# Local attention with 128-deep products for scores and values, and the local maxima subtracted by VectorE

### What is the reference?

```python
x = x + attn_a(layernorm(x), Wq, Wk, Wv, Wo)          # causal over 256 tokens, rope
x = x + ffn(layernorm(x), w_gate, w_up, w_down)       # quantised to 4 bits in blocks of 16
x = x + attn_b(layernorm(x), w_qkv, ln_w, w_proj)     # windows of 32 tokens
x = x + ffn(layernorm(x), w_gate, w_up, w_down)

def attn_b(x, w_qkv, ln_w, w_proj):
    xg = x.reshape(Bx, ng, LS, Cx)                    # LS = 32
    qkv = jnp.einsum('bglc,cd->bgld', xg, w_qkv)
    q, k, v = jnp.split(qkv, 3, axis=-1)
    q = rmsnorm(q, ln_w)                              # over all 128 channels
    k = rmsnorm(k, ln_w)
    ...                                               # to 16 heads of 8
    att = jnp.einsum('bghqd,bghkd->bghqk', q, k) * scale
    att = jnp.where(causal, att, -jnp.finfo(att.dtype).max)
    att = jax.nn.softmax(att, axis=-1)
    y = jnp.einsum('bghqk,bghkd->bghqd', att, v)
    ...
    return jnp.einsum('btc,cd->btd', y, w_proj)
```

### What does the change do?

The projection of the values writes them with the keys of a window on the partitions and the heads of a group spread over four quarters of the partitions; ScalarE copies them four times with a mask per quarter, so that `Vd` holds a block-diagonal matrix for each window and group. Queries and keys are copied four times each with masks in the same way (`Qd`, `Kd`), so that one 128-deep product gives all scores of a window (`lb`, a bank for each half of the tokens). VectorE takes the maxima of one bank and adds their negatives on the way to `probl` in SBUF, where exp works in place. Four heads of a window take one product for their values. Queries are normalised before the transpose, and the layer norm of the local block applies its full factor. `TIMES` and `FFN_TURNS` have new orders for all stages, of which the start of `FFN_TURNS` is shown and the rest left out.

```diff
 FFN_TURNS = [
-    ("a", 0, "up"), ("a", 0, "down"), ("a", 1, "up"), ("a", 1, "down"),
-    ("a", 2, "up"), ("b", 0, "up"), ("a", 2, "down"), ("b", 1, "up"),
-    ("a", 3, "up"), ("b", 0, "down"), ("a", 3, "down"), ("b", 2, "up"),
-    ("a", 4, "up"), ("a", 4, "down"), ("a", 5, "up"), ("b", 1, "down"),
-    ("a", 5, "down"), ("b", 3, "up"), ("a", 6, "up"), ("b", 2, "down"),
+    ("a", 0, "up"), ("a", 0, "down"), ("a", 1, "up"), ("a", 2, "up"),
+    ("a", 1, "down"), ("b", 0, "up"), ("a", 2, "down"), ("a", 3, "up"),
+    ("b", 0, "down"), ("a", 3, "down"), ("a", 4, "up"), ("b", 1, "up"),
+    ("a", 4, "down"), ("b", 2, "up"), ("a", 5, "up"), ("b", 1, "down"),
+    ("b", 3, "up"), ("a", 5, "down"), ("a", 6, "up"), ("b", 2, "down"),
...
-        identf, hm = identhm[:, 0:P], identhm[:, P:P + 4]
+        identhm = sb("identhm", [P, P + 8])
+
+        identf, hm, quarter = identhm[:, 0:P], identhm[:, P:P + 4], identhm[:, P + 4:P + 8]
         half = sb("half", [P, 4])
...
+        shl = sb("shl", [P, T])
         rql = sb("rql", [P, 2, 4])
-        evl = sb("evl", [P, T])
         xnl = sb("xnl", [P, T, D])
         xnTl = sb("xnTl", [P, SEQ])
         sql = sb("sql", [P, 2 * T, D])
         ssl = sb("ssl", [P, 4])
         qkn = sb("qkn", [P, 2, T, D])
-        qTl = sb("qTl", [P, SEQ])
-        Kd = sb("Kd", [P, 4, SEQ])
-        Vl = sb("Vl", [P, T, H, VL])
-        nmaxl = sb("nmaxl", [P, 32])
+
+        Kd = sb("Kd", [P, T * NWIN, GROUPS, LS])
+        Qd = sb("Qd", [P, T * NWIN, 4, LS])
+        Vd = sb("Vd", [P, T * NWIN, GROUPS, 4, VL])
+        nmaxl = sb("nmaxl", [P, T, NWIN * GROUPS])
         probl = sb("probl", [P, T, 4, P])
...
                 mm.then_inc(l.s_qkv_ps, 1)
-                for t in range(T):
-                    mm = pe.matmul(lb[:, 1, SEQ + t * D:SEQ + (t + 1) * D], xnTl[:, t * P:(t + 1) * P], wqkvb[:, 2 * D:3 * D], start=True, stop=True)
+
+                wv = wqkvb[:, 2 * D:3 * D].rearrange("p (g j d) -> p j g d", j=4, d=HD)
+                for w in range(T * NWIN):
+                    for j in range(4):
+                        mm = pe.matmul(lb[j * LS:(j + 1) * LS, 1, SEQ + w * LS:SEQ + (w + 1) * LS], xnTl[:, w * LS:(w + 1) * LS], wv[:, j, :, :],
+                                       start=True, stop=True, skip_group_check=True)
                 mm.then_inc(l.s_qkv_ps, 1)
...
-                pe.wait_ge(l_kd, b + 1)
-
-                for i in range(2):
-                    pe.matmul(lb[:, i, :], identb, mask_loc.unsqueeze(1).to_broadcast([P, 2, T * P]), start=True, stop=True, skip_group_check=True)
-                for gg in range(2):
-                    c0 = gg * T * P
-                    if gg:
-                        mm.then_inc(l_half, 1)
-                        yield
-                        pe.wait_ge(l_half, b + 1)
-                    for t in range(T):
-                        for n in range(NWIN):
-                            k0 = t * P + n * LS
-                            for i in range(2):
-                                g = 2 * gg + i
-                                rows = slice(32 * g, 32 * g + 32)
-                                mm = pe.matmul(lb[n * LS:(n + 1) * LS, i, c0 + t * P:c0 + (t + 1) * P], qTl[rows, k0:k0 + LS],
-                                               Kd[rows, :, k0:k0 + LS], start=False, stop=True, skip_group_check=True)
-                mm.then_inc(l.s_sc_ps, 1)
-                yield
-                pe.wait_ge(l.s_nmax, b + 1)
-                for i in range(2):
-                    mm = pe.matmul(lb[:, i, :], identf, nmaxl[:, 16 * i:16 * i + 16].unsqueeze(2).to_broadcast([P, 16, LS]),
-                                   start=False, stop=True, skip_group_check=True)
-                mm.then_inc(l_mx_ps, 1)
-                yield
+                pe.wait_ge(l_qd, b + 1)
+
                 for t in range(T):
                     if t:
                         yield
-                    else:
-                        pe.wait_ge(l.s_exp, T * (b + 1))
+                    pe.matmul(lb[:, t, :], identb, mask_loc.unsqueeze(1).to_broadcast([P, 2, T * P]), start=True, stop=True, skip_group_check=True)
+                    for n in range(NWIN):
+                        w = t * NWIN + n
+                        mm = pe.matmul(lb[:, t, n * P:(n + 1) * P], Qd[:, w, :, :].rearrange("p j q -> p (j q)"), Kd[:, w, :, :].rearrange("p g k -> p (g k)"),
+                                       start=False, stop=True, skip_group_check=True)
+                    mm.then_inc(l.s_sc_ps, 1)
+                for t in range(T):
+                    yield
                     pe.wait_ge(l_probT, T * b + t + 1)
-                    for c in range(H):
-                        h = 4 * (2 * (c // 4 % 2) + c // 8) + c % 4
+                    for g in range(GROUPS):
                         for n in range(NWIN):
-                            rows = slice(n * LS, (n + 1) * LS)
-                            mm = pe.matmul(lb[rows, 0, (t * H + h) * VL:(t * H + h + 1) * VL], probT[rows, t, c // 4, c % 4 * LS:(c % 4 + 1) * LS],
-                                           Vl[rows, t, h, :], start=True, stop=True, skip_group_check=True)
+                            mm = pe.matmul(lb[n * LS:(n + 1) * LS, t, g * 4 * VL:(g + 1) * 4 * VL], probT[:, t, n, g * LS:(g + 1) * LS],
+                                           Vd[:, t * NWIN + n, g, :, :].rearrange("p j e -> p (j e)"), start=True, stop=True, skip_group_check=True)
                 mm.then_inc(l.s_o_ps, 1)
...
-                act.wait_ge(lnw_loaded, 48)
-
-                act.activation(wqkvb[:, 2 * D:3 * D], wqkvb[:, 2 * D:3 * D], ACT.Copy, scale=-1.0)
...
-                centre(l, b, xnl, mvl)
+                act.wait_ge(l_sh, b + 1)
+                for t in range(T):
+                    ins = act.activation(xnl[:, t, :], xall[:, b, t, :], ACT.Identity, scale=rsl[:, 1, t:t + 1], bias=shl[:, t:t + 1])
+                ins.then_inc(l.s_xn, 1)
...
-                copy(qkn[:, 0, :, :], q4[:, :, 0, :]).then_inc(l_q, 1)
+                yield
+                act.wait_ge(l_rms, b + 1)
+                for t in range(T):
+                    ins = act.activation(qkn[:, 0, t, :], q4[:, t, 0, :], ACT.Copy, scale=rql[:, 1, t:t + 1])
+                ins.then_inc(l_q, 1)
                 yield
                 act.wait_ge(l.s_qkv_ps, 2 * b + 2)
-                act.wait_ge(l.s_rstd, 2 * b + 2)
-                for t in range(T):
-                    ins = act.activation(Vl[:, t, :, 0:HD], lb[:, 1, SEQ + t * D:SEQ + (t + 1) * D].rearrange("p (h d) -> p h d", h=H), ACT.Copy,
-                                         scale=rsl[:, 1, t:t + 1])
+                v = lb[:, 1, SEQ:2 * SEQ].rearrange("p (n d) -> p n d", d=HD)
+                for j in range(4):
+                    ins = act.activation(Vd[:, :, :, j, 0:HD].rearrange("p w g d -> p (w g) d"), v, ACT.Copy, scale=quarter[:, j:j + 1])
                 ins.then_inc(l.s_v, 1)
                 yield
                 act.wait_ge(l_qkT_ps, b + 1)
-                copy(qTl[:, :], lb[:, 1, 0:SEQ])
+                for g in range(GROUPS):
+                    act.activation(Kd[:, :, g, :], lb[:, 1, SEQ:2 * SEQ].rearrange("p (w k) -> p w k", k=LS), ACT.Copy, scale=quarter[:, g:g + 1])
                 for j in range(4):
-                    ins = act.activation(Kd[:, j, :], lb[:, 1, SEQ:2 * SEQ], ACT.Copy, scale=hm[:, j:j + 1])
-                ins.then_inc(l_kd, 1)
+                    ins = act.activation(Qd[:, :, j, :], lb[:, 1, 0:SEQ].rearrange("p (w q) -> p w q", q=LS), ACT.Copy, scale=hm[:, j:j + 1])
+                ins.then_inc(l_qd, 1)
                 yield
 
             def local2(b):
                 yield
-                act.wait_ge(l_mx_ps, b + 1)
-                s5 = lb[:, :, :].rearrange("p i (g t k) -> p (i g) t k", g=2, t=T)
                 for t in range(T):
                     if t:
                         yield
-                    act.activation(probl[:, t, :, :], s5[:, :, t, :], ACT.Exp, scale=rql[:, 1, t:t + 1]).then_inc(l.s_exp, 1)
+                    act.wait_ge(l_less, T * b + t + 1)
+                    act.activation(probl[:, t, :, :], probl[:, t, :, :], ACT.Exp).then_inc(l.s_exp, 1)
                 yield
...
-            pool.memset(Vl[:, :, :, HD:HD + 1], 1.0).then_inc(consts_set, 1)
+            pool.memset(Vd[:, :, :, :, :].rearrange("p w g j e -> p (w g j e)"), 0.0).then_inc(pool_chain, 1)
+            pool.wait_ge(pool_chain, RING + 1)
+            for j in range(4):
+                ins = pool.memset(Vd[j * LS:(j + 1) * LS, :, :, j, HD:VL].rearrange("p w g e -> p (w g) e"), 1.0)
+            ins.then_inc(consts_set, 1)
...
-                pool.tensor_tensor(evl[:, :], rsl[:, 0, :], eps[:, 1, 0:T], ALU.mult).then_inc(l_ev, 1)
                 yield
                 pool.wait_ge(l_ss, b + 1)
-                pool.wait_ge(l_ev, b + 1)
```

(376 more changed lines are left out.)

### What did one profiled run look like?

One profiled execution on the slowest core, in us unless ns is written; L12 is line 12 of the kernel. 1 busy time (PEld: TensorE's weight loads), 2 busy tenths in 40 slices (PEclk: granted clock), 3 DMA queues, 4 the chain that ended last, 5 costly groups with the idle time before them and its releaser, 6 DMA issues.

```text
span 437.8 us, 12067 instructions
## 1 busy us (share of the span) xinstructions
PE 356.9 (82%) x5005; PEld 236.8 (54%) x5005; DVE 272.3 (62%) x714; ACT 225.0 (51%) x583; POOL 149.6 (34%) x214
## 2 busy tenths in 40 slices
PE   3237799689798898989999999799999878878564
PEld 2124455456664675566566666566755645645333
DVE  2717207549678347867958956856866677654741
ACT  2310343264475348547647873578498476472421
POOL 4130124140451225136413540362460473332313
PEclk9755659599899958989999999779899999899665
DMA  6360062065000615001500150000000000000000
GB/s 180 95 126 0 4 146 72 19 141 86 4 3 3 146 40 108 1 7 36 106 10 18 46 97 4 3 1 3 18 1 1 15 3 1 15 12 3 13 13 12
DMA packets 33114, 17.67 MB, mean 40 GB/s; under 512 B 1874, under 2 KB 32914, under 8 KB 33060
## 3 DMA queue, kind: packets, MB, share of 16 engines
q1 hardware_dynamic: 32772, 16.78, 17.1%
q10 hardware_dynamic: 288, 0.13, 0.1%
HBM read 9.37 MB, written 7.34 MB: 38 GB/s over the span
## 4 chain that ended last, share of the span: by engine, by line
PE 53%; DVE 17%; ACT 12%; issue 7%; POOL 5%; DMA 3%; SPq 2%; DVEq 0%; POOLq 0%; ACTq 0%
PE fb L879 5%; DVE bmax L1371 4%; PE ffb L1011 4%; PE lb L960 4%; PE fb L797 3%; PE ffb L989 3%; PE ffb L993 3%; PE fb L836 3%; PE lb L946 3%; PE fb L867 3%; DMA Kf<-scr_f 3%; PE ffb L1005 2%; PE fb L838 2%; PE fb L869 2%; PE lb L780 2%
## 5 line engine op out<-in xcount | busy, mean ns | idle before, releaser
L1371 DVE TENSOR_REDUCE bmax<-fb 128x3 f32<-128x384 f32 x128 | 66.7, 548 | 27.9 <-PE fb L839 27.3
L1100 ACT ACTIVATE prob<-fb 128x384 f32<-128x384 f32 x128 | 59.5, 492 | 28.9 <-PE fb L870 28.3
L1270 POOL TENSOR_TENSOR fa__w<-fa__w,fa__c 128x704 f32<-128x704 f32 (+1 forms) x10 | 13.7, 1374 | 81.3 <-DVE fa__w L1500 81.3
L836 PE MATMUL fb<-Kf,Qf 48*128 48x256 bf16 x128 | 32.8, 301 | 10.4 <-DVE bmax L1371 4.9
L838 PE MATMUL fb<-maskb 64*128 64x256 bf16 x128 | 32.9, 301 | 0.0
L867 PE MATMUL fb<-Qf,Kf 51*128 51x256 bf16 x128 | 30.6, 298 | 1.2 <-ACT prob L1100 1.0
L879 PE MATMUL fb<-prob,Vf 128*32 128x128 f32 (+1 forms) x512 | 30.0, 356 | 1.1 <-ACT prob L1100 1.0
L869 PE MATMUL fb<-maskb 64*128 64x256 bf16 x128 | 30.3, 294 | 0.0
L960 PE MATMUL lb<-Vl,probT 32*32 32x9 f32 x2048 | 21.7, 175 | 7.0 <-issue 4.6
L836 PEld LDWEIGHTS fb<-Kf,Qf 48*128 48x128 bf16 x128 | 10.8, 95 | 27.9 <-DVE bmax L1371 16.5
L837 PE MATMUL fb<-Kf,Qf 48*128 48x128 bf16 x128 | 25.9, 235 | 0.0
(11 more groups left out here) (202 smaller groups left out, 939.4 us busy)
## 6 DMA issues: line engine op xcount, KB each, us to landing
scr_f<-partsf SPq DMA_DIRECT2D x16, 192.0 KB, 2.4
Qf<-scr_f SPq DMA_DIRECT2D x16, 192.0 KB, 3.8
Kf<-scr_f SPq DMA_DIRECT2D x16, 192.0 KB, 5.0
scr_f<-partsf SPq DMA_DIRECT2D x16, 128.0 KB, 1.9
xall<-in_L_attn_a_x_dram SPq DMA_DIRECT2D x8, 128.0 KB, 2.5
scr_f<-partsf SPq DMA_DIRECT2D x16, 64.0 KB, 1.6
out_dram<-xall SPq DMA_DIRECT2D x8, 128.0 KB, 1.8
ropet<-in_rope_dram SPq DMA_DIRECT2D x1, 512.0 KB, 3.7
```

What stands on the lines that cost most here:

```text
L836: pe.matmul(S[:, 128:384], Qf[k, g, 128:256], Kf[k, g, 0:256], start=True, stop=True, skip_group_check=True)
L1100: act.activation(prob[:, slot % 8, :], S[:, 0:384], ACT.Exp).then_inc(f.s_exp, 1)
L1270: pool.tensor_tensor(w.w[:, cols], w.w[:, cols], w.c[:, cols], ALU.subtract).then_inc(w.s_hdif, t1 - t0)
L1371: dve.tensor_reduce(bmax[:, h, 1:4], fb[:, h % 2, 0:384].rearrange("p (n k) -> p n k", k=P), AX.X, ALU.max).then_inc(bmax_done, 1)
```

### How long did it take before?

| | |
|---|---|
| median of 3 runs | 444.45 us (442.93 to 447.99) |
| the profiled execution | 439.61 us, span 437.8 us |
| mean granted clock of TensorE | 0.858 |
| TensorE busy (matmul) | 356.9 us, 82% of the span |
| VectorE busy | 272.3 us, 62% |
| ScalarE busy | 225.0 us, 51% |
| GpSimd busy | 149.6 us, 34% |
| chain that ended last | TensorE 53%, VectorE 17%, ScalarE 12%, issue 7% |

### What did the forecast say?

TensorE was taken to set the pace over the middle. From 444.45 us: 9 less for TensorE, 8 more for ScalarE and VectorE, 3 less in the last batch, 1.4 more at the start, 441.8; forecast 442, range 428 to 455.

### Did it help?

The edit saved 5.0% of the run time.

The changed kernel takes 420.09 us (median of 4 runs, 419.36 to 420.45). The kernel before, run beside it, takes 443.69 us (median of 4, 439.26 to 447.99). The ratio is 0.950, with a 95% interval from 0.942 to 0.957: 23.6 us less. Some runs of a kernel fall in a slow state, over 1.5% above its fastest; the ratios go by the fast runs alone, the medians by all.

The account below looks back on a forecast made before the run.

Parts of the forecast that it names:

- TensorE sets the pace over the middle, and work added to the other engines is not free: From 200 to 240 us TensorE is busy 38.45 of 40 us; engines wait for each other in short turns.
- TensorE's value products lose about 0.9 us per batch: Windowed attention's values: 256 records of 9 columns, 2.7 us, become 64 of 36, probably 1.8 us per batch.
- The value projection: Windowed attention on TensorE: from 4 records to 64 small ones, about 1.0 us more per batch.
- The maxima's product is 1.9 us, the scores gain 0.8 us: TensorE per batch: four maxima records of 1.88 us go; scores become 16 full-size records, 0.8 us more.
- ScalarE gains 18 us, VectorE 11: Masked copies and a split query copy add 2.2 us per batch on ScalarE; two additions add 1.4 on VectorE.
- A quarter to a third of the 29 us added to ScalarE and VectorE comes to the path, 8 us: Of 29 us of added ScalarE and VectorE work over eight batches, 8 us was to lengthen the run.
- Some 3 us come back since the local chain is shorter in the last batch: Last batch, where nothing else is left to fill the local chain: some 3 us less.
- 1.4 us more at the start, since VectorE waits for GpSimd's fills: At the start GpSimd fills another 1152 columns before releasing the other engines: 1.4 us more.
- The way in which it was to end slower: ScalarE's copies and VectorE's additions, ahead of causal exp and maxima, cost over half their 29 us: about 452 us; slower 0.31.

### Why was the prediction wrong?

The main cause of the 23.6 us is the number of matmuls in the local values. The old kernel made them in 2048 records of nine columns, the new one makes them in 512 of 36. With that one thing changed in the kernel before, in its old order, and with the probabilities of three heads in four left out, it took 431.4 us against 444.8: 13.4 us by the medians, over half of the gain (by the interval of the ratio 5 to 14 us). With the values of the changed kernel put back into products of nine columns, it took 459.8 us and not 420.1.

A small product costs TensorE twice. First its slot: in both shapes a record follows the other in 8.4 to 8.7 ns at a granted clock of 1.00, whether it has 9 or 36 columns, so three quarters of the records are three quarters of the time (21.7 us busy before, 6.8 after). Then its instructions: TensorE's busy stretch breaks off in the middle of a step, for 2.0 us at 151 us in the kernel before and for 2.2 us on average in each batch of the changed kernel with nine-column products. A fetch of 16 KB on the instruction queue begins near the start of each such break, and work resumes 1.2 to 1.6 us after it has landed. The granted clock falls from 1.00 to 0.50 beside each of the eight breaks of the nine-column kernel, and its rows of other work take 12.8 us more; whether the breaks cause the drops isn't shown. With about the same TensorE time added to the changed kernel as 64 large matmuls in place of 1536 small records, there were no such breaks in the values, and the cost was 11.2 us instead of 39.7.

The Trainium skill, "Runtime: NRT & Kernel Launch", section "Instruction fetch mechanics", says that each engine's instructions are refilled in blocks of 16 KiB by a DMA queue of its own; the traces agree on the size (0.66 MB in 40 fetches). It adds that dispatch is slower than the refill, which hides it. Here it isn't hidden: 17.5 us of TensorE's idle time stand at it in the kernel with the nine-column products. "TensorEngine Tiling (Array Packing)" of the same Trainium skill, section "Instruction Overhead", says that a matmul with a few columns takes as long as one with some 60; the equal pitch of 9 and 36 columns agrees, though the mean record is longer with 36 columns (196 ns against 175 in the old order).

Point by point:

- "TensorE sets the pace over the middle, and work added to the other engines is not free" was right. 17.4 us of added mask products cost 11.2 us, and the product for the maxima, put back with VectorE's addition taken out, cost 7.4 us. VectorE's share of the chain that ended last rose from 17 to 25%, and TensorE's fell from 53 to 39%.
- "TensorE's value products lose about 0.9 us per batch" was the step that failed, by its size. It took the new records' pitch, 37 ns, from the causal value products, which have the same weights but 128 or 256 columns. The measured pitch is 8.7 ns, and the group fell by 14.9 us in eight batches, 1.9 us each. The value projection, in 64 small records in place of 4, was put at +1.0 us per batch; it measured +0.14 (5.0 to 6.1 us in all). So TensorE lost 23.5 us in the four groups, where 8 to 10 were forecast.
- TensorE's idle gaps that end with "issue" in the kernel before had no term, and that failed too. The row of the value products showed 4.6 us of them, another row 2.1, and they fell to 0.3 us.
- "The maxima's product is 1.9 us, the scores gain 0.8 us" was right: 15.5 us in eight batches is 1.94 each, and 5.8 us is 0.73. The 0.8 doesn't follow from its own terms, 1.9 us less 0.8 us of weight loads, which is 1.1; the old scores were busy for 1.4 us per batch.
- "ScalarE gains 18 us, VectorE 11" was right for ScalarE (17.2) and half of it for VectorE (21.5). The additions are 10.9 us of it, as counted; the shifts for the layer norm are 2.9, and two reductions in place of one 1.2. Much of the other 6.5 us is in operations that the change leaves alone and whose records are longer, the one that writes `fa__xw` in the feed-forward block for instance (3.3 to 5.1 us); why wasn't tried.
- "A quarter to a third of the 29 us added to ScalarE and VectorE comes to the path, 8 us" isn't measured by a run of its own, and it depends on the order, which the sum had not judged. In the changed kernel TensorE's gaps that don't end with "issue" grew by 16.3 us, 13.8 of them in waits for VectorE, so the term looks too small rather than too large. With the new work in the old order the kernel took 459.4 us, 16 us more than before, and TensorE waited 18.2 us for ScalarE's normalised input and masked copies, against 3.6 before and 1.6 in the changed kernel. The reverse mixture, old work in the new order, took 472.5 us: its value products stalled for 18.2 us in place of 4.6. So neither half gave the gain alone, with the few new steps where they were put.
- "Some 3 us come back since the local chain is shorter in the last batch" was right in kind: from VectorE's first statistics to its last addition the windowed attention of the last batch takes 26.9 us in place of 31.9.
- "1.4 us more at the start, since VectorE waits for GpSimd's fills" was nearly right for VectorE's start: 6.41 - 4.76 = 1.65 us. Whether this reaches the end time wasn't tried.
- The way in which it was to end slower, ScalarE's copies and VectorE's additions on the path in order ahead of other work, is what the new work does in the old order (459 us where 452 was named), and not what the change does.

Put together, for the two profiled executions: 437.8 - 23.5 of TensorE's busy time in the four groups - 5.6 in its other work - 6.4 of its stalls + 16.3 of its other waits = 418.6 us, the span after. The forecast had about -9 for the first, nothing for the second and third, and 8 - 3 + 1.4 for the last. So TensorE's work and stalls fell by far more than forecast, and the waits grew by more too. TensorE's clock doesn't explain the gain. The kernel before with few value products had a mean granted clock of 0.859, the kernel before 0.858, and still took 13.4 us less by the medians; and the changed kernel took 419.8 us at a clock of 0.880, where a run of the kernel before took 440.9 us at 0.894.

What stays open: how the rest of the gain, some 10 us by the medians, splits between the maxima's product (7.4 us in the new order), the deeper scores and the new order. Both kernels with mixed parts are slower than the one before, so these don't add, and other places for the few new steps could change either of them. The stalls are laid to the instruction fetches by their times in the traces; no run moved a fetch by itself. How much of a stall's cost is the lower clock behind it is open too.

### What carries over to other kernels?

Count TensorE's instructions in a step, and not only its columns. If hundreds of products of a few columns stand in a row, look for idle gaps that end with "issue" inside the row, and merge them, even at the price of multiplying zeros. Take the pitch of a record from records of the same width and height. And when a change moves work from one engine to others under a fixed order, judge it with an order made for it: the same work took 420 us in one order and 459 us in an older one, with its new steps fitted in by hand.

### What did the runs show of the hardware?

- A float32 record with 32 columns of weights and 9 or 36 columns moved follows the last in 8.4 to 8.7 ns at a granted clock of 1.00, with four quarters of the array's columns in turn (the nine-column ones at 0.50 in 13.5 to 13.9 ns). The pitch is equal for 32-deep and 128-deep ones (group busy 7.4 and 6.8 us for 512).
- With 256 such records in a row per batch, TensorE stood still for 1.7 to 2.5 us, eight times in eight batches, after 46 to 240 records, while one block of 16 KB came in on the instruction queue. The fetch itself took 0.9 to 1.4 us, and work resumed 1.2 to 1.5 us after it had landed.
- With 512 value records in place of 2048 the old order needed 27 fetches and not 39. By that a block holds an estimated 256 instructions: 1536 records with 1536 weight loads, over 12 blocks.
- With 64 such records per batch (the value products of both halves after the change) none of TensorE's gaps before them ends with "issue".
- Beside each of the eight stalls the granted clock fell from 1.00 to 0.50, for 3.4 to 17.1 us.
